# A step's products with V moved between its score matmuls, in a one-core transformer kernel

## The chip, the cores and the metric

The kernel runs on 1 core of one Trainium2 chip. The metric is the device time of one execution in microseconds; for a group of runs the median is given.

## The reference

Two layers over 1024 tokens of width 512, in float32, all in one launch. Each sublayer is added to its input after a layer norm:

```
x = x + L0_attn(norm(x))      # a linear layer whose weight is masked in blocks of 32 x 32
x = x + L0_ffn(norm(x))       # silu(x W1') * (x W3'), then W2'; 4-bit weights, hidden 1376
x = x + L1_attn(norm(x))      # 32 heads of 16, 8 heads of keys and values, no mask
x = x + L1_ffn(norm(x))       # signs of a weight, scaled by a softmax over 8 experts
```

The change touches the third line alone:

```
q = bitnet_linear(h, q_weight, q_scale)      # signs of the weight, scaled; 32 heads
k = bitnet_linear(h, k_weight, k_scale)      # 8 heads, each used by 4 heads of q
v = bitnet_linear(h, v_weight, v_scale)
scores = einsum('bhqd,bhkd->bhqk', q, k) / sqrt(16)
attn = softmax(scores, axis=-1)
out = einsum('bhqk,bhkd->bhqd', attn, v)
```

## The kernel before

**Stages.** TensorE, VectorE (DVE), ScalarE (ACT), GpSimd (POOL) and SyncE (SP, which issues the DMAs) each have a program of their own, written out in order by hand; semaphores join them. There is no planner: an engine runs its list in the order of the code. Up to about 300 us the first three stages run (masked linear layer, feed-forward, projections to Q, K and V); then come the attention and, from about 715 us, the last feed-forward in ticks of the eight token tiles.

**Units and steps.** Attention is cut into 16 units U (UNITS): one of 8 heads of keys and values, with its 4 heads of queries (REP), and one half of the tokens as queries (512, DIM columns). A unit has 8 steps s (TT), one for each tile of 128 keys. For every step and head j, one column score (score_cols, L1259) computes 128 keys x 512 queries into a PSUM bank, ScalarE takes the exponential of it into PR (L694), and weigh (L1263 to L1274) multiplies the four results of a step with V, four groups of columns of the array side by side, and adds them up over the 8 steps in PSUM bank 6.

**The maxima.** The softmax needs the maximum over all keys ahead of the exponentials. So every score is computed twice. The row scores (score_rows, L1241) of a later unit give 128 queries x 1024 keys in two halves c, one bank each, and VectorE reduces both halves at once (L965). Two rows, e = 0 and 1, are done in a step, each with its own pair of banks (2, 3 and 4, 5), which is free again when its reduction is done. After 16 rows the maxima are negated (L971, L973), transposed on TensorE in step 5 (CHAIN; maxima, L1249), copied by ScalarE (L666) and placed by DMA as two further rows of QS, so that the column scores come out with the maximum subtracted.

**The rings.** Column scores and that transpose share three banks, 0, 1 and 7 (KEYBANKS), in turns. A column score waits until the exponential three turns before it is done (key_bank_free). Without the transpose this means, for the scores of step s + 1 that are computed in step s: j = 0 waits for the exponential (s, 1), j = 1 for (s, 2), j = 2 for (s, 3), and j = 3 for (s + 1, 0). PR has two slots, by the parity of the step.

**Halves of the array.** A score contracts over 48 or 50 rows, so two fit on the array, on rows 0 to 63 and 64 to 127. By HEAD_AT the column scores j = 0 and 1 lie on the upper 64 rows and j = 2 and 3 on the lower; the row scores with e = 0 lie on the lower and those with e = 1 on the upper. One on either half can run at the same time.

**What weigh waits for.** All four exponentials of its step (L1265). In step 0 of a unit also vs_done (V of the unit copied by GpSimd, L484) and ot_done: ScalarE copies bank 6 of the unit before into OT (L699). On ScalarE that copy stands in attend at s = 1 behind the exponential of j = 0.

**The queue of Q.** QS has a ring of four slots. In each even unit from 2 to 12, VectorE finishes the values of the next pair of units (which_finite at L978 in step 0, the copy at L982 behind the reductions of step 1), ScalarE takes the high part (L640, behind the exponentials of s = 2), GpSimd the low part (L450), and SyncE issues six DMAs from QP to QS (L345). In step 4, rows(0, 0) waits for them (qs_loaded, L1381).

**Ticks.** At the end of three of the last steps (TICK_AT) TensorE runs parts of the last stage, end_tick; the first, at unit 14, step 6, is eight transposes (L1285).

Of the kernel before, what the change touches and what calls it, by code (L numbers as in the profile page):

```python
# [56 lines left out]
def build(nc, A, out):  # L57
    with ExitStack() as ctx:
        sems = {}

        def sem(name):
            if name not in sems:
                sems[name] = ctx.enter_context(nc.semaphore(name))
            return sems[name]
# [1031 lines left out]
        def _(pe):  # L1096
# [55 lines left out]
            for half in range(2):  # L1152
                h0, h1 = HALVES[half], HALVES[half + 1]
                for h in range(h0, h1):
                    par = h % 2
# [78 lines left out]
            def score_rows(n, slot, g, i, c, first):  # L1234

                b = 2 + 2 * (i % 2)
                if c == 0 and not first:
                    pe.wait_ge(sem("max_done"), n - 1)
                at = LANE * (i % LANES)
                j, qt = i // LANES // QT, i // LANES % QT  # L1240
                ins = pe.matmul(PS[:, b + c], QS[at:at + SROWS, slot, j, P * qt:P * qt + P],  # L1241
                                KS[at:at + SROWS, g, DIM * c:DIM * c + DIM], start=True, stop=True)
                if c == CH - 1:
                    ins.then_inc(sem("score_done"), 1)

            def maxima(U, par):
                pe.wait_ge(sem("nm_done"), U + 1)
                key_bank_free(pe, max_turn(U))
                pe.transpose(PS[0:2 * MAXT, key_bank(max_turn(U)), 0:P], f32(NM[:, par]).rearrange("p a e i -> p (a e i)"),  # L1249
                             ID[:]).then_inc(sem("nmt_done"), 1)  # L1250

            def score_cols(U, s, j):

                turn = key_turn(U, s, j)
                if s == 0 and j == 0:
                    pe.wait_ge(sem("m_loaded"), U * (16 * LANES) + 16 * LANES)
                key_bank_free(pe, turn)
                at = LANE * (HEAD_AT[j] % LANES)
                pe.matmul(PS[:, key_bank(turn)], KS[at:at + MROWS, U & (KVH - 1), P * s:P * s + P],  # L1259
                          QS[at:at + MROWS, U & (RING - 1), HEAD_AT[j] // LANES], start=True, stop=True).then_inc(  # L1260
                              sem("keyscore_done"), 1)

            def weigh(U, par, s, first):  # L1263

                pe.wait_ge(sem("exp_done"), U * (TT * REP) + REP * (s + 1))  # L1265
                if s == 0:
                    pe.wait_ge(sem("vs_done"), U + 1)
                    if not first:
                        pe.wait_ge(sem("ot_done"), U)
                for j in range(REP):  # L1270
                    at = 32 * HEAD_AT[j]
                    ins = pe.matmul(PS[at:at + 32, 6], VS[:, par, s], PR[:, s % 2, j], start=(s == 0),  # L1272
                                    stop=(s == TT - 1), tile_position=(0, at))
                ins.then_inc(sem("pv_done"), 1)  # L1274
# [92 lines left out]
            def attend(U, par, first, last, left):  # L1367

                for s in range(TT):
                    def cols(j):  # L1370
                        if s + 1 < TT:
                            score_cols(U, s + 1, j)
                        elif not last:
                            score_cols(U + 1, 0, j)

                    def rows(e, c):
                        i = AHEAD + 2 * s + e
                        if i < left:
                            V = U + 1 if i < MAXT else U + 2
                            if i == MAXT and c == 0:  # L1380
                                pe.wait_ge(sem("qs_loaded"), V * QS_SEM + QS_SEM)  # L1381
                            score_rows(U * MAXT + MAXT + i, V & (RING - 1), V & (KVH - 1), i % MAXT, c, False)

                    if s == CHAIN and left >= MAXT:
                        maxima(U + 1, 1 - par)
                    cols(0)
                    rows(0, 0)
                    rows(0, 1)
                    cols(1)
                    cols(2)  # L1390
                    rows(1, 0)
                    cols(3)
                    rows(1, 1)
                    weigh(U, par, s, first)
                    if isinstance(U, int) and (U, s) in TICK_AT:
                        end_tick(TICK_AT.index((U, s)))

# [20 lines left out]
            for j in range(REP):  # L1418
                score_cols(0, 0, j)
            pe.wait_ge(sem("sob_means"), 1)  # L1420
            attend(0, 0, True, False, 2 * MAXT)
            attend(1, 1, False, False, 2 * MAXT)
            for U in range(2, UNITS - 2):
                attend(U, U % 2, False, False, 2 * MAXT)
# [85 lines left out]
```

## Time and profile before

| | before |
|---|---|
| median of 3 runs | 825.84 us (825.73 to 827.9) |
| the profiled execution, as timed | 830.78 us |
| its span | 829.0 us |
| TensorE matmul busy | 712.0 us (86%) |
| TensorE weight loads busy | 419.2 us (51%) |
| VectorE busy | 614.2 us (74%) |
| ScalarE busy | 394.5 us (48%) |
| GpSimd busy | 167.9 us (20%) |

The shares are means over stages with different limits, so they don't tell what a step of the attention waits for; that takes a timeline of one step, in which the start of each instruction is set beside the end of what it waits for. Matmuls are pipelined and their ends are modelled, so distances between their starts are the safer reading.

### The profile page before, as it was taken

To read this page: it belongs to the slowest core of one execution; us is meant where nothing else is said; L and a number is where in the kernel's file an instruction comes from. 1 tells how busy PE (TensorE), PEld (TensorE's weight loads), DVE (VectorE), ACT (ScalarE), POOL (GpSimd) and SP (SyncE) were. 2 spreads that over 40 slices of the span, in tenths; PEclk is the share of its full clock that TensorE was granted. 3 is DMA by queue.
4 is the path that set the end of the run, shared out by engine and by line. 5 is a ranking of instruction groups with operands and counts; after the bars stand their busy time and mean duration, and the time that the engine had idled before them with its cause. 6 is when DMAs were issued, how large, how long until landed. Compare 5 with 4: busy or idle time off the path is not lost.

```text
span 829.0 us, 10351 instructions
## 1 busy us (share of the span) xinstructions
PE 712.0 (86%) x3658; PEld 419.2 (51%) x3658; DVE 614.2 (74%) x855; ACT 394.5 (48%) x751; POOL 167.9 (20%) x158
## 2 busy tenths in 40 slices
PE   3889989999999539998998989889897998877876
PEld 2767768878788413333333333333332333456654
DVE  6998786177776537798896878879787971689983
ACT  2433332023312203587785877767686887522321
POOL 3442331032111400220200202020020000133452
PEclk9989999999999855699997999989899999966879
DMA  9613433021000990000101000010100000000001
GB/s 293 133 44 92 125 102 89 1 80 47 1 1 7 125 195 11 10 21 9 37 2 40 2 21 19 15 26 2 40 2 21 20 2 1 1 1 0 1 38 64
DMA packets 19062, 36.04 MB, mean 43 GB/s; under 512 B 4264, under 2 KB 5544, under 8 KB 18504
## 3 DMA queue, kind: packets, MB, share of 16 engines
q1 hardware_dynamic: 19016, 35.43, 17.8%
q8 instruction: 29, 0.48, 0.2%
q14 instruction: 17, 0.14, 0.1%
HBM read 23.39 MB, written 2.10 MB: 31 GB/s over the span
## 4 chain that ended last, share of the span: by engine, by line
PE 50%; DVE 21%; ACT 10%; issue 6%; DMA 5%; POOL 4%; SPq 3%; POOLq 0%; DVEq 0%; ACTq 0%
PE PS L1272 14%; PE PS L1259 14%; ACT sb_PR L694 7%; DMA sb_QS<-sb_QP 5%; PE PS L1111 4%; PE PS L1112 4%; PE PS L1113 4%; PE PS L1241 3%; SPq L345 3%; DVE sb_MX L965 2%; DVE sb_W2F L841 2%; DVE sb_XN L787 2%; PE PS L1297 2%; PE PS L1298 1%; DVE sb_XE L1046 1%
## 5 line engine op out<-in xcount | busy, mean ns | idle before, releaser
L965 DVE TENSOR_REDUCE sb_MX<-PS 128x1 f32<-128x1024 f32 x256 | 302.2, 1219 | 85.1 <-PE PS L1241 85.0
L694 ACT ACTIVATE sb_PR<-PS 128x512 f32<-128x512 f32 x512 | 266.6, 603 | 78.0 <-PE PS L1259 78.0
L1241 PE MATMUL PS<-sb_KS,sb_QS 48*128 48x512 f32 x512 | 207.9, 504 | 34.1 <-DMA sb_QS<-sb_QP 30.8
L1259 PE MATMUL PS<-sb_QS,sb_KS 50*128 50x512 f32 x512 | 195.5, 471 | 26.1 <-ACT sb_PR L694 19.1
L1259 PEld LDWEIGHTS PS<-sb_QS,sb_KS 50*128 50x128 f32 x512 | 89.4, 196 | 175.0 <-ACT sb_PR L694 144.9
L1272 PE MATMUL PS<-sb_PR,sb_VS 128*32 128x512 f32 x1024 | 144.9, 639 | 1.2
L1241 PEld LDWEIGHTS PS<-sb_KS,sb_QS 48*128 48x128 f32 x512 | 91.9, 207 | 57.5 <-issue 22.0
L1111 PE MATMUL PS<-sb_XNH,sb_WH 128*128 128x512 f32 x176 | 70.4, 400 | 7.2 <-POOL sb_WL L422 5.6
L1112 PE MATMUL PS<-sb_XNL,sb_WH 128*128 128x512 f32 x176 | 69.3, 394 | 0.0
L1113 PE MATMUL PS<-sb_XNH,sb_WL 128*128 128x512 f32 x176 | 69.2, 393 | 0.0
L450 POOL TENSOR_TENSOR sb_QP<-sb_YP,sb_QP 128x512 fp32r<-128x512 f32 x8 | 10.3, 1284 | 170.5 <-ACT sb_QP L640 170.5
L1111 PEld LDWEIGHTS PS<-sb_XNH,sb_WH 128*128 128x128 f32 x176 | 33.6, 191 | 16.9 <-POOL sb_WL L422 7.7
L422 POOL TENSOR_TENSOR sb_WL<-sb_WF,sb_WH 128x1024 fp32r<-128x1024 f32 x11 | 26.1, 2375 | 76.1 <-ACT sb_WH L561 76.1
L1272 PEld LDWEIGHTS PS<-sb_PR,sb_VS 128*32 128x32 f32 x1024 | 20.9, 109 | 36.1 <-ACT sb_PR L694 24.0
L1113 PEld LDWEIGHTS PS<-sb_XNH,sb_WL 128*128 128x128 f32 x176 | 33.5, 190 | 7.1
L1112 PEld LDWEIGHTS PS<-sb_XNL,sb_WH 128*128 128x128 f32 x176 | 33.6, 191 | 6.8
L410 POOL TENSOR_TENSOR sb_RSTD<-sb_MV,sb_NHALF 128x1 f32<-128x1 f32 (+2 forms) x26 | 15.3, 587 | 99.7 <-DVE sb_MV L919 37.0
L515 POOL TENSOR_TENSOR sb_EL<-sb_EF,sb_EH 128x512 fp32r<-128x512 f32 x16 | 21.6, 1348 | 67.8 <-ACT sb_EH L683 67.8
L1111 PE MATMUL PS<-sb_W2H,sb_HH 128*128 128x512 f32 x88 | 34.8, 396 | 0.0
L484 POOL COPY sb_VS<-sb_V 128x128 f32 (+1 forms) x16 | 4.7, 291 | 148.0 <-PE PS L1272 145.7
L1113 PE MATMUL PS<-sb_W2H,sb_HL 128*128 128x512 f32 x88 | 34.3, 390 | 0.0
L1112 PE MATMUL PS<-sb_W2L,sb_HH 128*128 128x512 f32 x88 | 34.3, 390 | 0.0
(185 smaller groups left out, 1018.1 us busy)
## 6 DMA issues: line engine op xcount, KB each, us to landing
sb_QS<-sb_QP SPq DMA_DIRECT2D x96, 64.0 KB, 2.2
sb_P<-in_p SPq DMA_DIRECT2D x22, 256.0 KB, 2.8
sb_S<-in_s SPq DMA_DIRECT2D x22, 256.0 KB, 4.1
sb_KS<-sb_KP SPq DMA_DIRECT2D x12, 256.0 KB, 12.4
sb_S<-in_s SPq DMA_DIRECT2D x44, 64.0 KB, 2.6
sb_X<-in_x SPq DMA_DIRECT2D x4, 512.0 KB, 8.9
out<-sb_ZO SPq DMA_DIRECT2D x8, 256.0 KB, 2.0
sb_RAW<-in_wqkv SPq DMA_DIRECT2D x6, 256.0 KB, 4.8
```

The lines of the kernel that those rows point to most:

```text
L345: sp.dma_start(f32(QS[at:at + HD, slot]), f32(QP[of:of + 32, Q_PART[r]])).then_inc(sem("qs_loaded"), 16)
L422: pool.tensor_tensor(WL[:, par], WF[:].rearrange("p (w k) o -> p w k o", w=2), f32(WH[:, par]), ALU.subtract).then_inc(sem("wl_done"), 1)
L515: pool.tensor_tensor(EL[:, kind, t % 2], EF[:, kind, t % 2], f32(EH[:, kind, t % 2]), ALU.subtract).then_inc(sem(f"le{kind}_done"), 1)
L694: act.activation(PR[:, s % 2, j], PS[:, key_bank(key_turn(U, s, j))], ACT.Exp, scale=float(HD) ** -0.5).then_inc(sem("exp_done"), 1)
L787: ins = dve.tensor_scalar(dst[:, C], src[:, C], MV[:, t, 0:1], RSTD[:, t:t + 1], ALU.subtract, ALU.mult)
L965: dve.tensor_reduce(MX[:, par, i % LANES, i // LANES:i // LANES + 1], PS[:, b:b + 2], mybir.AxisListType.XY, ALU.max).then_inc(sem("max_do ...
L1111: pe.matmul(dst, stat[0], mov[0], start=first, stop=False)
L1112: pe.matmul(dst, stat[0], mov[1], start=False, stop=False)
L1113: return pe.matmul(dst, stat[1], mov[0], start=False, stop=last)
L1241: ins = pe.matmul(PS[:, b + c], QS[at:at + SROWS, slot, j, P * qt:P * qt + P], KS[at:at + SROWS, g, DIM * c:DIM * c + DIM], start=True, st ...
L1259: pe.matmul(PS[:, key_bank(turn)], KS[at:at + MROWS, U & (KVH - 1), P * s:P * s + P], QS[at:at + MROWS, U & (RING - 1), HEAD_AT[j] // LANE ...
L1272: ins = pe.matmul(PS[at:at + 32, 6], VS[:, par, s], PR[:, s % 2, j], start=(s == 0), stop=(s == TT - 1), tile_position=(0, at))
```

## The change

Within a step s of attend, weigh (the products with V) moves from the end of the eight score matmuls to their middle, behind the first four. The second column score, cols(1), moves ahead of rows(0, 1). Nothing is added or removed, and no other engine's program is touched.

```diff
                         maxima(U + 1, 1 - par)
                     cols(0)
                     rows(0, 0)
+                    cols(1)
                     rows(0, 1)
-                    cols(1)
+                    weigh(U, par, s, first)
                     cols(2)
                     rows(1, 0)
                     cols(3)
                     rows(1, 1)
-                    weigh(U, par, s, first)
                     if isinstance(U, int) and (U, s) in TICK_AT:
                         end_tick(TICK_AT.index((U, s)))
```

## Rows read from the trace of the kernel before

**Rows 1.** The page: chain by line; groups as busy us, mean ns | idle.
```profile
PE PS L1272 14%; PE PS L1259 14%; ACT sb_PR L694 7%; DMA sb_QS<-sb_QP 5%; PE PS L1111 4%; PE PS L1112 4%; PE PS L1113 4%; PE PS L1241 3%; SPq L345 3%; DVE sb_MX L965 2%; DVE sb_W2F L841 2%; DVE sb_XN L787 2%; PE PS L1297 2%; PE PS L1298 1%; DVE sb_XE L1046 1%
...
L965 DVE TENSOR_REDUCE sb_MX<-PS 128x1 f32<-128x1024 f32 x256 | 302.2, 1219 | 85.1 <-PE PS L1241 85.0
L694 ACT ACTIVATE sb_PR<-PS 128x512 f32<-128x512 f32 x512 | 266.6, 603 | 78.0 <-PE PS L1259 78.0
```

**Rows 2.** Timeline of a plain step: start us, us, what, [idle before <-releaser].
```profile
510.43 0.50 PE L1259 MATMUL PS<-sb_QS,sb_KS 50*128 50x512 f32 x1
...
510.76 0.39 PE L1259 MATMUL PS<-sb_QS,sb_KS 50*128 50x512 f32 x1
510.76 0.39 PE L1241 MATMUL PS<-sb_KS,sb_QS 48*128 48x512 f32 x1
...
510.96 2.06 ACT L694 ACTIVATE sb_PR<-PS 128x512 f32<-128x512 f32 x4 [0.54 <-PE PS L1259]
511.00 0.40 PE L1259 MATMUL PS<-sb_QS,sb_KS 50*128 50x512 f32 x1
...
511.19 2.36 DVE L965 TENSOR_REDUCE sb_MX<-PS 128x1 f32<-128x1024 f32 x2 [0.24 <-PE PS L1241]
...
511.61 0.49 PE L1259 MATMUL PS<-sb_QS,sb_KS 50*128 50x512 f32 x1
...
512.03 1.06 PE L1272 MATMUL PS<-sb_PR,sb_VS 128*32 128x512 f32 x8
...
513.03 0.49 PE L1259 MATMUL PS<-sb_QS,sb_KS 50*128 50x512 f32 x1
```

**Rows 3.** Timeline, step 0 of a unit: exponential, copy to OT, products with V.
```profile
505.59 0.60 ACT L694 ACTIVATE sb_PR<-PS 128x512 f32<-128x512 f32 x1 [0.54 <-PE PS L1259]
...
506.08 0.59 ACT L699 ACTIVATE sb_OT<-PS 128x512 f32<-128x512 f32 x1
...
506.82 1.07 PE L1272 MATMUL PS<-sb_PR,sb_VS 128*32 128x512 f32 x8
```

**Rows 4.** Timeline, products with V on both sides of the transpose of step 5.
```profile
517.23 1.06 PE L1272 MATMUL PS<-sb_PR,sb_VS 128*32 128x512 f32 x8
...
520.05 1.07 PE L1272 MATMUL PS<-sb_PR,sb_VS 128*32 128x512 f32 x8
```

**Rows 5.** Timeline, steps 1 to 4 of an even unit (unit 10).
```profile
578.46 1.06 PE L1272 MATMUL PS<-sb_PR,sb_VS 128*32 128x512 f32 x8
...
579.89 0.73 DVE L982 COPY_PREDICATED sb_YP<-sb_FIN,sb_YC 128x512 f32<-128x512 int32 x1
...
580.72 0.63 ACT L640 ACTIVATE sb_QP<-sb_YP 128x512 fp32r<-128x512 f32 x1 [1.28 <-DVE sb_YP L982]
581.25 2.04 ACT L694 ACTIVATE sb_PR<-PS 128x512 f32<-128x512 f32 x4
...
582.32 1.06 PE L1272 MATMUL PS<-sb_PR,sb_VS 128*32 128x512 f32 x8
...
588.23 0.50 PE L1241 MATMUL PS<-sb_KS,sb_QS 48*128 48x512 f32 x1 [1.81 <-DMA sb_QS<-sb_QP]
...
589.37 1.37 PE L1272 MATMUL PS<-sb_PR,sb_VS 128*32 128x512 f32 x8
```

**Rows 6.** The chain in order of time: the transposes of the first tick.
```profile
688.16 1.02 PE PS L1285 x8
```

**Rows 7.** Stretches: us, PE PEld DVE ACT POOL busy (count), PEclk, DMA share, GB/s.
```profile
506.10:527.30 21.20, 20.02 (x130) 7.88 (x129) 19.36 (x20) 17.27 (x36) 3.96 (x4) 1.00 0.01 2
575.10:601.70 26.60, 22.78 (x130) 8.53 (x129) 19.80 (x20) 17.90 (x36) 2.23 (x4) 0.87 0.13 31
581.90:585.90 4.00, 3.79 (x26) 1.23 (x26) 3.04 (x3) 3.44 (x7) 1.09 (x2) 1.00 0.21 49
589.40:593.20 3.80, 3.80 (x19) 1.34 (x18) 2.90 (x3) 2.85 (x7) 0.00 (x0) 0.58 0.03 6
...
391.00:396.00 5.00, 4.59 (x22) 1.62 (x26) 2.64 (x4) 3.41 (x8) 1.51 (x2) 0.66 0.22 52
```

## The prediction

> **What bounds the kernel now.** Start with the page's costliest groups and its chain [rows 1]. From about 338 us to 715 us the kernel runs attention: 16 units of 8 steps, both counted from 0. The two largest lines of the chain are the products with V (L1272) and the column scores (L1259), 14% of the span each, and the exponentials (L694) come third. A large share on the chain doesn't yet say what a step waits for, so the second view is the timeline of one step [rows 2]. There a step lasts 513.03 - 510.43 = 2.60 us, though its VectorE work is 2.36 us and its ScalarE work 2.06 us. Neither fills it. I name four pairs of score matmuls, each one column score and one row half that start together: P1, P2, P3, P4, and W for the products with V. The order is now P1 P2 P3 P4 W. What ends the step is a loop, read from [rows 2]:
> - W to P1 of the next step: 513.03 - 512.03 = 1.00 us
> - P1 to its exponential e0: 510.96 - 510.43 = 0.53 us
> - e0 to P4, which waits for it by the bank ring: 511.61 - 510.96 = 0.65 us (0.60 us of exponential [rows 1] and 0.05 us of signal)
> - P4 to W: 512.03 - 511.61 = 0.42 us.
>
> The sum is 2.60 us, the step exactly. W itself waits for nothing there: its four exponentials have ended when P1 of its step starts (510.96 + 2.06 is 513.02, P1 is at 513.03), long before it. The distance from the last exponential to its W is the slack that the old order has.
>
> **Part 1, the order inside a pair.** In the old code the second pair is rows(0, 1), cols(1), in the new one cols(1), rows(0, 1). Both already start at the same time, 510.76 us [rows 2], as the members of the other three pairs do. So this part removes and adds nothing: 0 us. If the second pair came late by 0.1 us, the slack of 0.44 us behind it (below) would cover it.
>
> **Part 2, W between P2 and P3: a plain step.** W still waits for all four exponentials of its own step (L1265). The columns for e2 and e3 are now queued on TensorE behind the W before. A new loop closes:
> - W to P3, the first pair behind it: 1.00 us, as W to P1 now
> - P3 to e2: 0.53 us, as P1 to e0 now, both being first after W
> - e2 to e3: four take 2.06 us and one takes 0.60 us, so they start (2.06 - 0.60)/3 = 0.487 us apart
> - e3 until it has ended: 0.60 us
> - its end to W: not in the trace for a plain step. The ends are 0.05 us (e0 to P4, a wait of the same form, [rows 2]) and 0.15 us (W itself behind the copy to OT, which ends at 506.08 + 0.59 = 506.67 for a W at 506.82, [rows 3]). The second has more waits to pass, the first is another instruction; I take 0.09 us.
>
> The sum is 2.71 us (2.67 to 2.77), 0.11 us more than now. Nothing else is later than that: TensorE alone would need 1.00 + 0.33 (P3 to P4) + 0.24 + 0.24 + 0.42 = 2.23 us, so P2 is issued 0.44 us before W may start. VectorE has a loop too. From W: P4 at 1.33 us, its reduction 0.43 us later (as 511.19 - 510.76) at 1.76, the next pair's reduction 1.14 us behind it (2.36 us for two less 1.22 us for one [rows 1, 2]) at 2.90, its end and signal at 4.17, where P1 two steps on may start, and W 0.24 + 0.42 us later at 4.83: 2.42 us a step. It is not the bound. 128 steps x 0.11 us = **+14 us** (9 to 22).
>
> **Part 3, the first step of a unit.** There W also waits for ot_done: ScalarE copies the old bank 6 into OT only behind exponential e0 of the next step (L699). Now that copy lies beside P3 and P4 and W starts at 506.82, a step of 2.76 us, 0.16 us over the plain one [rows 3]. In the new order, counted from the W before: e3 starts at 1.00 + 0.53 + 0.487 = 2.02 us, the next e0 at 2.50 us, the copy at 2.99 us, its end is at 3.58 us and W at 3.72 us. And e2, e3 of the next step stand behind that W, so nothing makes it good: 3.72 - 2.71 = 1.01 us against 0.16 us. 15 units x 0.85 us = **+13 us** (12 to 14).
>
> **Part 4, step 5, with the transpose of the maxima.** It takes a turn of the bank ring, so P2 of this step must wait for e3, the one that W waits for. Then W starts P2 to W, 0.42 us, later than in a plain step. Now the transpose costs 520.05 - 517.23 - 2.60 = 0.22 us [rows 4]. 15 x 0.20 us = **+3 us** (0 to 4).
>
> **Part 5, even units, where Q is split and loaded.** In units 2, 4, ... 12 the VectorE copy (L982), ScalarE's part (L640), GpSimd's and six DMAs of SyncE form a chain, and rows(0, 0) of step 4 waits for the DMA. No queue of it is reordered; what changes is when its inputs come. Now the W to W times are 582.32 - 578.46 = 3.86 us and, over two steps, 589.37 - 582.32 = 7.05 us: 1.26 + 1.85 = 3.11 us over plain [rows 5]. In the new order, from W of step 1: P4 at 1.33, reduction at 1.76, the copy 1.14 us later at 2.90, ScalarE's part another 0.83 us later (580.72 - 579.89) at 3.73. Behind it e0 at 4.26 (581.25 - 580.72), e3 at 5.72, W of step 3 at 6.41, where two plain steps would be 5.42: 0.99 us. The DMA lands 588.23 - 580.72 = 7.51 us behind ScalarE's part, at 11.24; P2 0.33 us later and W 0.42 us after that at 11.99, where a plain step would have 9.12: 2.87 us. Together 3.86 us, 0.75 us more than now. 6 units x 0.75 us = **+4.5 us** (2 to 7).
>
> **Part 6, the end ticks.** Three of them stand behind a step. Now they lie between W and P1 on the loop, at 1.02 us for the first [rows 6]. In the new order they follow P4, and 0.44 us of each lies in TensorE's slack: 3 x 0.44 = **-1.3 us**.
>
> The Trainium skill bears on it: TensorE: Matmul & The Clock Gate, section The HAM clock gate, says that the gate sets the clock by how busy TensorE was lately. By that rule alone every one of the 15 pauses could drop the clock, which is the rival of the clock below; the trace agrees with it behind the stall of 1.81 us and at 391 us, and not at 581.9 us.
>
> **Sum.** 14 + 13 + 3 + 4.5 - 1.3 + 6 = **+39 us**. The profiled execution's 829.0 us of span (830.78 us as timed) becomes 868 us (870). The median of the runs without the profile is 825.84 us, 4.9 us below the profiled one, and I set the sum on it: 825.84 + 39 = **865 us**.
>
> **Rivals.**
> 1. TensorE fills its pause (faster). The old order lets TensorE wait 0.37 us before P4 (0.61 us against 0.24 us [rows 2]); if P1 and P2 ahead of W decouple the loops, the step falls to VectorE's 2.36 us. The point from which it decides: e3 must have ended 0.35 us earlier than the five terms of part 2 say. Parts 3 to 6 stay: -0.24 x 128 = -31, + 13 + 3 + 4.5 - 1.3 = -11 us, **815 us**. For it: ScalarE idles 0.54 us a step. Against it: every term of the loop is a measured one. Chance 0.02. Half way, at VectorE's loop of 2.42 us, it is -23 + 19 = -4 us (822 us): 0.02.
> 2. The pauses keep the clock down (slower still). Every unit start is followed by a drop at 2.3 us, 15 in place of 3: +28 us on the forecast, **893 us**. For it: the pause of the first even unit. Against it: the one at 580 us, which is as long and left the clock at 1.00. Chance 0.12.
> 3. Only the unit starts pay. If P3 hands over to e2 in the 0.43 us of the second pair (510.76 to the reduction at 511.19 [rows 2]) and not in the 0.53 us of a first one, the loop is 2.61 us and plain steps cost nothing; with that and no clock drop, parts 2 and 7 fall away: 13 + 3 + 4.5 - 1.3 = +19 us, **845 us**. Chance 0.10.
> 4. The change does not do what it says. For the pairing that is so: each pair held one column score and one row half before (part 1). For the move of W it can't be, as W's place in TensorE's queue is what the queue runs. As no measurable change at all it gets 0.02 (826 us).
>
> **How the numbers follow.** The forecast has 0.72 and its own bounds: low, without drops, 9 + 12 + 0 + 2 - 1.3 = +22 us (848 us); high, with 7 drops of 2 us, 22 + 14 + 4 + 7 - 1.3 + 14 = +60 us (886 us). The range takes in most of rival 3: 847 to 885 us, some 8 in 10. A measurement of this kernel can tell 0.3% (2.5 us) from no change; by the cases, faster 0.04, within it 0.02, slower 0.94.
>
> **What would show it.** Plain steps W to W of 2.67 to 2.77 us with ScalarE idle just before e2, not before e0; TensorE idle before W, waiting for L694; unit starts of 3.7 us with W behind L699; step 5 at 3.1 us; even units with a DMA stall near 3 us; the clean unit at about 23.1 us against 21.20 us. A plain step under 2.60 us, or a W that does not wait for L694, would prove the loop wrong; a clean unit with a granted clock under 1.00 would move weight to rival 2.

## The result, and the profile after

| | before | after |
|---|---|---|
| median of the runs | 826.87 us (4 runs) | 875.45 us (4 runs, 874.36 to 878.71) |
| profiled execution, as timed | 830.78 us | 875.48 us |
| its span | 829.0 us | 873.7 us |

The ratio is 1.058, with a 95% interval of 1.0524 to 1.0636. By the medians the change makes the kernel slower by 48.6 us. Between the two profiled executions it is 44.7 us of span; the one of the kernel before took 3.9 us more than the median of its runs here, the one of the changed kernel did not. What follows explains the 44.7 us.

The page of the changed kernel, its groups as busy us, mean ns | idle before, releaser. They answer to [rows 1].

```profile
PE PS L1272 16%; PE PS L1259 15%; ACT sb_PR L694 7%; DMA sb_QS<-sb_QP 4%; PE PS L1111 4%; PE PS L1112 4%; PE PS L1113 4%; PE PS L1241 3%; SPq L345 2%; DVE sb_W2F L841 2%; DVE sb_XN L787 2%; PE PS L1297 2%; PE PS L1298 1%; DVE sb_MX L965 1%; DVE sb_XE L1046 1%
...
L965 DVE TENSOR_REDUCE sb_MX<-PS 128x1 f32<-128x1024 f32 x256 | 304.8, 1221 | 116.7 <-PE PS L1241 115.8
L694 ACT ACTIVATE sb_PR<-PS 128x512 f32<-128x512 f32 x512 | 268.9, 601 | 131.3 <-PE PS L1259 131.3
...
L1272 PE MATMUL PS<-sb_PR,sb_VS 128*32 128x512 f32 x1024 | 155.4, 682 | 16.8 <-ACT sb_OT L699 15.9
```

A reduction and an exponential cost what they did. ScalarE's idle time ahead of its exponentials grew from 78.0 to 131.3 us. A wait that was not among the large ones before stands at the products with V: 15.9 us for the copy to OT (L699), which is 15 unit starts at 1.06 us.

The timeline of a plain step (start us, us, what, [idle before <-releaser]) answers to [rows 2]; between its two products with V lie P3, P4, P1 and P2, in this order.

```profile
580.22 1.07 PE L1272 MATMUL PS<-sb_PR,sb_VS 128*32 128x512 f32 x8
581.21 0.50 PE L1259 MATMUL PS<-sb_QS,sb_KS 50*128 50x512 f32 x1
...
581.55 0.39 PE L1259 MATMUL PS<-sb_QS,sb_KS 50*128 50x512 f32 x1
...
581.75 2.07 ACT L694 ACTIVATE sb_PR<-PS 128x512 f32<-128x512 f32 x4 [0.60 <-PE PS L1259]
581.78 0.40 PE L1259 MATMUL PS<-sb_QS,sb_KS 50*128 50x512 f32 x1
...
582.01 2.36 DVE L965 TENSOR_REDUCE sb_MX<-PS 128x1 f32<-128x1024 f32 x2 [0.31 <-PE PS L1241]
582.40 0.49 PE L1259 MATMUL PS<-sb_QS,sb_KS 50*128 50x512 f32 x1
...
582.88 1.06 PE L1272 MATMUL PS<-sb_PR,sb_VS 128*32 128x512 f32 x8
```

The step is 582.88 - 580.22 = 2.66 us (2.67 us in most). ScalarE now idles ahead of e2, the first of the four exponentials at 581.75, which waits for P3. Its second, e3, starts 0.49 us later and ends at 582.84; W starts 0.04 us after that. P2, at 582.40, is issued when e2 ends (581.75 + 0.60 + 0.05), by the bank ring.

The timeline of a unit start answers to [rows 3].

```profile
593.98 1.06 PE L1272 MATMUL PS<-sb_PR,sb_VS 128*32 128x512 f32 x8
...
595.51 1.58 ACT L694 ACTIVATE sb_PR<-PS 128x512 f32<-128x512 f32 x3 [0.61 <-PE PS L1259]
...
596.96 0.62 ACT L699 ACTIVATE sb_OT<-PS 128x512 f32<-128x512 f32 x1
...
597.44 0.63 ACT L694 ACTIVATE sb_PR<-PS 128x512 f32<-128x512 f32 x1
...
597.72 0.64 PE L1272 MATMUL PS<-sb_PR,sb_VS 128*32 128x512 f32 x4 [1.05 <-ACT sb_OT L699]
```

From W to W it takes 3.74 us. Three exponentials (e2, e3 and the next e0) stand ahead of the copy, and W behind it, as the prediction has it.

Of the even units, unit 10 answers to [rows 5]: W of step 1, the chain of Q, the stall of step 4.

```profile
600.39 1.06 PE L1272 MATMUL PS<-sb_PR,sb_VS 128*32 128x512 f32 x8
...
603.33 0.75 DVE L982 COPY_PREDICATED sb_YP<-sb_FIN,sb_YC 128x512 f32<-128x512 int32 x1
...
604.17 0.63 ACT L640 ACTIVATE sb_QP<-sb_YP 128x512 fp32r<-128x512 f32 x1 [1.17 <-DVE sb_YP L982]
...
606.80 1.06 PE L1272 MATMUL PS<-sb_PR,sb_VS 128*32 128x512 f32 x8
...
611.69 0.49 PE L1241 MATMUL PS<-sb_KS,sb_QS 48*128 48x512 f32 x1 [2.92 <-DMA sb_QS<-sb_QP]
...
612.42 1.93 PE L1272 MATMUL PS<-sb_PR,sb_VS 128*32 128x512 f32 x8
```

W of step 3 comes 606.80 - 600.39 = 6.41 us after that of step 1, W of step 4 another 5.62 us later. Behind it the products take 1.93 us in place of 1.06 us: in that stretch (612.42 to 614.35 us) the granted clock is 0.50, which is 1.2 GHz.

The granted clock by stretches (us, then busy us of PE, PEld, DVE, ACT, POOL with their counts, PEclk, DMA share, GB/s) answers to [rows 7]: unit 13, units 2, 10, 11 and 4, and unit 15, the last; then a part of unit 15.

```profile
681.10:703.90 22.80, 20.42 (x133) 7.72 (x129) 19.18 (x19) 17.21 (x34) 0.30 (x1) 1.00 0.01 1
384.20:415.50 31.30, 26.17 (x133) 8.83 (x129) 20.33 (x20) 17.88 (x35) 4.15 (x5) 0.78 0.11 26
598.10:626.20 28.10, 22.48 (x133) 7.82 (x129) 20.39 (x20) 17.84 (x35) 4.21 (x5) 0.93 0.13 29
626.20:650.20 24.00, 21.99 (x133) 8.18 (x129) 19.27 (x19) 17.22 (x34) 2.01 (x3) 0.93 0.01 1
438.40:469.40 31.00, 27.49 (x133) 9.31 (x129) 20.30 (x20) 17.87 (x35) 4.17 (x5) 0.73 0.11 26
727.40:759.70 32.30, 30.12 (x118) 12.63 (x114) 8.24 (x16) 15.90 (x30) 3.08 (x3) 0.62 0.00 1
...
728.20:752.20 24.00, 23.22 (x73) 9.92 (x74) 1.32 (x3) 10.58 (x20) 1.27 (x1) 0.50 0.00 1
```

A clean unit, without the DMA chain of Q and without a drop of the clock, is 22.8 us at a clock of 1.00. Unit 11, which has no DMA chain, lost 1.1 us behind its unit start (0.93). Even units take from 28.0 to 31.3 us. And the last unit, where no row scores are left, takes 32.3 us at 0.62: for 24.0 us of it the granted clock stayed at 0.50, though TensorE was busy for 23.22 us of them. That is the part I had not seen.

One more wait belongs to the change. In the last step of the last unit no scores are left to compute. In the old order its products with V therefore follow those of the step before at once (16 in 2.11 us); in the new order they still wait for the exponentials of e2 and e3, whose scores stand behind the W before. The timeline of the kernel before:

```profile
715.47 2.11 PE L1272 MATMUL PS<-sb_PR,sb_VS 128*32 128x512 f32 x16
```

And that of the changed kernel:

```profile
756.66 1.06 PE L1272 MATMUL PS<-sb_PR,sb_VS 128*32 128x512 f32 x8
...
759.32 1.93 PE L1272 MATMUL PS<-sb_PR,sb_VS 128*32 128x512 f32 x8 [0.94 <-ACT sb_PR L694]
```

**Where the 44.7 us come from**, by distances from W to W in the two traces:

| term | before | after | count | us |
|---|---|---|---|---|
| plain step | 2.605 | 2.67 | 128 | +8 |
| unit start, over a plain step | 0.155 | 1.07 | 15 | +14 |
| step 5, over a plain step | 0.22 | 0.42 | 15 | +3 |
| waits of an even unit, over plain steps | 3.09 | 4.01 | 6 | +5.5 |
| end ticks | 1.02 | 0.67 (first) | 3 | -1 |
| last step of the last unit | 1.05 | 2.66 | 1 | +1.6 |
| the rest, 44.7 less the above | | | | +14 |

The rest is the clock, and it can be placed. Without a clock loss an even unit would take 22.84 + 4.01 = 26.85 us after, and 21.21 + 3.09 = 24.30 us before. The six of them took 19.3 us more than that after (31.32, 31.05, 27.98, 31.07, 28.04, 30.95) and 12.8 us before (24.33, 28.11, 26.60, 26.59, 26.61, 26.35): +6.5 us. Units 7 and 11 lost 1.1 us each. The last unit lost some 9.5 us after and 1.5 us before: +8 us. Together that is 17 us. Some 3 us of that come back outside these units: the first W comes 3.7 us earlier (338.11 us against 341.85 us; about 1 us of it, as 512.03 - 511.00 in [rows 2], is W's place ahead of P3 and P4), step 1 of the first unit took 1.1 us longer before (3.71 us), and the stage behind the attention 1.9 us longer after.

### The profile page after: what moved, and what is told of

Its sections match the earlier page's. It is cut to its first block, busy times and chain, and to the rows that moved or that the text cites. A ratio compares the mean times of both kernels' runs of the same rounds, so it can differ in the third digit from the quotient of the medians.

```text
span 873.7 us, 10351 instructions
## 1 busy us (share of the span) xinstructions
PE 739.1 (85%) x3658; PEld 418.4 (48%) x3658; DVE 616.7 (71%) x855; ACT 394.2 (45%) x751; POOL 168.5 (19%) x158
## 4 chain that ended last, share of the span: by engine, by line
PE 52%; DVE 20%; ACT 11%; issue 5%; DMA 5%; POOL 4%; SPq 3%; POOLq 0%; DVEq 0%; ACTq 0%
PE PS L1272 16%; PE PS L1259 15%; ACT sb_PR L694 7%; DMA sb_QS<-sb_QP 4%; PE PS L1111 4%; PE PS L1112 4%; PE PS L1113 4%; PE PS L1241 3%; SPq L345 2%; DVE sb_W2F L841 2%; DVE sb_XN L787 2%; PE PS L1297 2%; PE PS L1298 1%; DVE sb_MX L965 1%; DVE sb_XE L1046 1%
## 5 line engine op out<-in xcount | busy, mean ns | idle before, releaser
L694 ACT ACTIVATE sb_PR<-PS 128x512 f32<-128x512 f32 x512 | 268.9, 601 | 131.3 <-PE PS L1259 131.3
L1241 PE MATMUL PS<-sb_KS,sb_QS 48*128 48x512 f32 x512 | 219.6, 512 | 39.1 <-DMA sb_QS<-sb_QP 35.8
L1259 PE MATMUL PS<-sb_QS,sb_KS 50*128 50x512 f32 x512 | 208.8, 490 | 20.7 <-ACT sb_PR L694 14.0
L1259 PEld LDWEIGHTS PS<-sb_QS,sb_KS 50*128 50x128 f32 x512 | 92.2, 203 | 199.1 <-ACT sb_PR L694 148.0
L1272 PE MATMUL PS<-sb_PR,sb_VS 128*32 128x512 f32 x1024 | 155.4, 682 | 16.8 <-ACT sb_OT L699 15.9
L1241 PEld LDWEIGHTS PS<-sb_KS,sb_QS 48*128 48x128 f32 x512 | 94.0, 209 | 62.3 <-issue 22.0
```

Source lines behind the costliest of these rows:

```text
L694: act.activation(PR[:, s % 2, j], PS[:, key_bank(key_turn(U, s, j))], ACT.Exp, scale=float(HD) ** -0.5).then_inc(sem("exp_done"), 1)
```

## The experiments

**The order inside the pairs alone.** The kernel before, with the changed kernel's pairs and the products with V back at the end:

```diff
                     rows(0, 0)
-                    rows(0, 1)
                     cols(1)
+                    rows(0, 1)
                     cols(2)
```

> The kernel before with the second pair in the new order (cols(1), then rows(0, 1)) and the products with V (W) back at the end of the step. Theory, part 1 of the prediction: each pair already ran side by side, so 826.9 us, within 0.3% of before, plain step 2.60 us. Rival, the new order inside a pair carries part of the loss (an upper-half matmul right behind an upper-half one): a plain step of up to 2.67 us, +0.07 x 128 = +9 us, 836 us.

Measured: 829.5 us against 830.36 us, ratio 0.999 (0.996 to 1.0019), plain step 2.605 us. The whole loss belongs to the place of W.

**W one pair earlier and one pair later.** These two test the way of writing down the loops, since it gives each of the two kernels another bound. (The remarks behind # in this cut and the later ones are not in the code.)

```diff
                     cols(0)
                     rows(0, 0)
+                    weigh(U, par, s, first)      # earlier: P1 W P2 P3 P4
                     cols(1)
                     rows(0, 1)
-                    weigh(U, par, s, first)
                     cols(2)
                     rows(1, 0)
+                    weigh(U, par, s, first)      # later, in a kernel of its own: P1 P2 P3 W P4
                     cols(3)
```

> The changed kernel with W one pair earlier: P1 W P2 P3 P4. Theory, each exponential whose columns stand behind W lengthens the loop by one exponential: W to P2 1.00, to e1 0.53, e1 to e3 2 x 0.487, e3 0.60, signal 0.05: a plain step of 3.15 us, 0.48 us more than the changed kernel, some 910 to 920 us in all. Rival, the loss of the change is only that W's two switches now stand amid the score matmuls or that TensorE runs at a lower clock: a plain step near 2.67 us, 870 to 880 us.

Measured in one run: 939.21 us, some 20 us over what was expected; 3.27 us a plain step. In the last unit, where there are no row scores, the step is 3.15 us, as this timeline of its products with V shows:

```profile
816.11 1.07 PE L1272 MATMUL PS<-sb_PR,sb_VS 128*32 128x512 f32 x8
819.26 1.06 PE L1272 MATMUL PS<-sb_PR,sb_VS 128*32 128x512 f32 x8 [0.49 <-ACT sb_PR L694]
822.42 1.08 PE L1272 MATMUL PS<-sb_PR,sb_VS 128*32 128x512 f32 x4 [1.43 <-ACT sb_PR L694]
```

So ScalarE's loop is 3.15 us to the hundredth, the one further exponential behind W adding 0.48 us. With row scores VectorE's loop is longer still, as a plain step with rows(0, 0) between its two W shows:

```profile
627.85 1.07 PE L1272 MATMUL PS<-sb_PR,sb_VS 128*32 128x512 f32 x8
...
630.69 0.49 PE L1241 MATMUL PS<-sb_KS,sb_QS 48*128 48x512 f32 x1 [0.17 <-DVE sb_MX L965]
631.11 1.07 PE L1272 MATMUL PS<-sb_PR,sb_VS 128*32 128x512 f32 x8
```

W parts the two halves rows(0, 0) and rows(0, 1), and their bank pair is filled only after it. That I had not expected for this kernel, only for the next.

> The changed kernel with W one pair later: P1 P2 P3 W P4. The ScalarE loop alone would be short here: W to P4 1.00, to e3 0.53, e3 0.60, signal 0.05 = 2.18 us, and over P3, which also waits for e3, 2.60 us. Theory, with VectorE's loop: the two row halves of e = 1 are now parted by W, so from W: P4 1.00, its reduction 0.43 to 0.53, its end 1.22, signal 0.06, P3 of the next step which needs the banks, W 0.42 behind: a plain step of 3.13 to 3.23 us, some 890 to 900 us. Rival, only ScalarE's loop counts: 2.60 us a step, 835 us.

Measured in one run: 911.63 us, some 12 us over what was expected; 3.27 us a plain step. The timeline of one, W, rows(1, 0) of P3, and W:

```profile
501.88 1.07 PE L1272 MATMUL PS<-sb_PR,sb_VS 128*32 128x512 f32 x8
...
503.41 2.06 ACT L694 ACTIVATE sb_PR<-PS 128x512 f32<-128x512 f32 x4 [1.01 <-PE PS L1259]
503.45 2.35 DVE L965 TENSOR_REDUCE sb_MX<-PS 128x1 f32<-128x1024 f32 x2 [0.87 <-PE PS L1241]
...
504.73 0.49 PE L1241 MATMUL PS<-sb_KS,sb_QS 48*128 48x512 f32 x1 [0.17 <-DVE sb_MX L965]
505.15 1.06 PE L1272 MATMUL PS<-sb_PR,sb_VS 128*32 128x512 f32 x8
```

rows(1, 0) waits for VectorE (503.45 + 1.22 + 0.06 = 504.73) and W stands 0.42 us behind it. In the last unit, without row scores, the same order takes 2.60 to 2.61 us a step. Both loops are there, and the longer one rules: 1.57 us to the reduction (0.57 us more than W to P4), in place of the 1.43 to 1.53 us that I had put.

**The copy to OT earlier.** On ScalarE alone, with TensorE as in the changed kernel:

```diff
-                        if s == 1 and j == 0 and not first:
+                        if s == 0 and j == 1 and not first:
                             act.wait_ge(sem("pv_done"), U * TT)
                             act.activation(OT[:, U - 1], PS[:, 6], ACT.Copy)...
```

> The changed kernel (875.5 us), with ScalarE's copy of bank 6 into OT moved from behind exponential (step 1, j = 0) to behind exponential (step 0, j = 1). Theory: the unit start is a chain W -> P3 -> e2, e3 -> next e0 -> copy -> W of 3.74 us; with the copy in ScalarE's idle time ahead of e2 it starts 1.06 + 0.05 us behind W and delays e2 by 0.16 us, so the unit start is 2.83 us, 15 x 0.91 = 14 us less, and the low clock that followed some unit starts (second steps of 3.8 us) goes with it, another 5 us: 857 us, plain step unchanged at 2.67 us. Rival, the pause at the unit start belongs to something else that W waits for there (vs_done of GpSimd): 875 us, unit start still 3.7 us.

Measured: 849.74 us, ratio to before 1.0238 (1.0184 to 1.0292), 7 us better than expected. The unit start is 2.76 us. ScalarE's copy now starts in its idle time and e2 right behind it:

```profile
617.72 0.60 ACT L699 ACTIVATE sb_OT<-PS 128x512 f32<-128x512 f32 x1 [0.21 <-PE PS L1272]
...
618.21 2.06 ACT L694 ACTIVATE sb_PR<-PS 128x512 f32<-128x512 f32 x4
```

15 x 0.98 = 14.7 us are the waits, and the last unit, in which nothing else was changed, fell from 32.3 us at a clock of 0.62 to 22.8 us at 1.00:

```profile
714.50:737.30 22.80, 20.52 (x115) 8.75 (x115) 7.09 (x15) 16.76 (x33) 2.41 (x3) 1.00 0.00 1
```

The last unit varies by itself: in a later kernel (ten further matmuls in the stalls, below), in which it and its unit start of 3.74 us are those of the changed kernel, it took 25.8 us at 0.87:

```profile
734.50:760.30 25.80, 23.03 (x114) 10.21 (x114) 7.99 (x16) 16.24 (x31) 3.07 (x3) 0.87 0.00 1
```

Still, the drops of the clock behind the unit starts go with the pauses there. In the changed kernel step 1 was longer than 2.67 us in six of 15 units (3.81 to 3.83 us in units 4, 7, 8, 11 and 12, 3.02 us in unit 15). In the three kernels with the early copy and the new order (this one and two further on), at a unit start of 2.76 us, that happened in none of 45. The length of the pause alone doesn't decide it, though: with W one pair earlier the unit start is 4.23 us, and step 1 was at its full-clock length in all 15 units. The edit gives back 22.5 of the 44.7 us of span. What it doesn't give back is the clock loss of the even units: theirs is 21 us over the waits (28.95, 30.33, 28.97, 28.94, 28.99 and 29.82 us, where the waits alone make 25.8 us), as large as in the changed kernel. So that part does not come from the unit starts. It goes with the longer stall of step 4; that the longer stall is its reason is argued, not shown.

The same edit on the kernel before tells whether the early place is simply better.

> The kernel before with the early copy into OT (behind exponential (step 0, j = 1)), the same edit that took 0.98 us from each unit start of the changed kernel. Theory: in the old order e2 and e3 of step 0 stand ready ahead of W of the unit before, so ScalarE has no idle time there; the copy waits for that W (start + 1.06 + 0.05), then e2 at 1.60, e3 at 2.08, e0 at 2.57 us in place of 1.53 us, and the unit start becomes 2.60 + 1.04 = 3.64 to 3.73 us in place of 2.76 us: 15 x 0.9 to 1.0 = +14 us, with some loss of clock 840 to 850 us. Rival, the early copy is the better place in either order: 826 us or less.

Measured: 846.53 us beside 833.51 us of the kernel before on the same chip, one run each; the unit start rises from 2.76 to 3.68 or 3.69 us:

```profile
509.90 1.07 PE L1272 MATMUL PS<-sb_PR,sb_VS 128*32 128x512 f32 x8
...
511.04 0.60 ACT L699 ACTIVATE sb_OT<-PS 128x512 f32<-128x512 f32 x1 [1.12 <-PE PS L1272]
...
511.53 3.04 ACT L694 ACTIVATE sb_PR<-PS 128x512 f32<-128x512 f32 x6
...
513.59 1.06 PE L1272 MATMUL PS<-sb_PR,sb_VS 128*32 128x512 f32 x8
```

In the old order ScalarE would have gone on with e2 there; now it waits 1.12 us for W of the unit before. The two places fit one order each, and part 3 was a loss of the pairing of W's place and the copy's place, not of either.

**TensorE kept busy in its pauses.** To measure the clock by itself, further score matmuls are put where TensorE waits. They write banks that the real row scores overwrite, so the results stay the same; each takes 0.24 us at 2.4 GHz (as 511.00 - 510.76 in [rows 2]).

```diff
+            def fill(U, bank, free, count):
+                pe.wait_ge(sem("max_done"), free)
+                at = 0 if bank == 2 else LANE
+                V = U + 1
+                for k in range(count):
+                    pe.matmul(PS[:, bank + k % 2], QS[at:at + SROWS, V & (RING - 1), 0, 0:P],
+                              KS[at:at + SROWS, V & (KVH - 1), 0:DIM], start=True, stop=True)
...
+                            if i == MAXT and c == 0 and par == 0 and U >= 2:
+                                fill(U, 2, U * MAXT + MAXT + i - 1, 10)      # 6 in the kernel before
                             if i == MAXT and c == 0:
                                 pe.wait_ge(sem("qs_loaded"), V * QS_SEM + QS_SEM)
...
                     rows(0, 1)
+                    if s == 0 and not first and not last:             # in this kernel alone
+                        fill(U, 4, U * MAXT + MAXT + AHEAD, 5)
                     weigh(U, par, s, first)
```

> The changed kernel with ten such matmuls in the stall of step 4 of the even units and five behind P2 of each unit start, ahead of W's wait. The waits themselves stay (unit start 3.74 us, stall step 5.6 us). Theory, part 7 with its true size: the clock costs the changed kernel some 20 us in the six even units (28.0 to 31.3 us where the waits make 26.9) and 6 us in second steps of 3.8 us: 875 - 26 = 849 us. Rival, the clock is no large term and the size that was missed lies in waits: 870 us or more.

Measured: 866.94 us, ratio 1.0434 (1.0361 to 1.0508). The five matmuls at the unit starts were misplaced: they waited for a reduction that ends 3.0 us after W, and made each unit start but the last 4.43 us, 14 x 0.69 = 9.7 us of new wait. That the kernel is still 6.7 us of span faster leaves 16 us for the clock. Some 4 us of them lie behind the attention, where nothing was changed, so the further matmuls account for 12 us at most. Unit 8, which took 31.07 us at 0.73 in the changed kernel:

```profile
548.60:576.10 27.50, 24.37 (x145) 10.12 (x144) 20.36 (x20) 17.84 (x35) 4.14 (x5) 1.00 0.13 30
```

26.8 us and the 0.69 us of its unit start, at full clock.

> The changed kernel with the ten further score matmuls in the stall of step 4 of the even units alone (those at the unit starts waited for VectorE and held W back by 0.69 us each, 4.43 us in place of 3.74 us). Theory: unit starts 3.74 us again; even units that fell to the low clock behind the stall come to 26.9 us where the clock was full ahead of it; 10 to 20 us under the changed kernel's 875 us, 855 to 865 us. Rival, the clock costs less than 5 us of it: 870 us or more.

Measured: 873.3 us, ratio 1.0528 (1.046 to 1.0596): nearly nothing. Here the clock was low in four of the six even units (4, 6, 8, 12) before the stall was reached, behind the pauses of the unit start and of step 2 (steps of 3.8 us ahead of the stall, where the waits alone make 2.67), and then the further matmuls run at half the speed. In units 2 and 10 it was full up to the stall and fell all the same, although the stall was filled. The rival has the number right. But it is not that the clock costs little, as unit 8 of the previous kernel and units 4 and 8 of the next show.

> The changed kernel with the early copy into OT (849.7 us) and ten such matmuls in the stall of step 4 of the even units. Theory: six even units fall from some 29.3 to 25.9 us: 20 us less, 830 us, about the time of the kernel before; what stays is the plain step of 2.67 us (8 us), step 5 (3 us) and the longer wait for Q (6 us). Rival, clock not set by idling: 850 us.

Measured: 846.94 us, in runs from 836.45 to 854.08; the profiled one has a span of 841.3 us. Its units 4 and 8, the same program:

```profile
433.50:459.30 25.80, 23.21 (x141) 9.46 (x139) 20.35 (x21) 17.82 (x36) 2.54 (x5) 1.00 0.14 32
531.70:563.10 31.40, 30.03 (x141) 12.07 (x139) 20.34 (x21) 17.87 (x36) 2.54 (x5) 0.73 0.11 26
```

25.8 us is the waits alone; 31.4 us is what the clock makes of it when it falls ahead of the stall and the filling matmuls themselves take twice as long. Expected were 830 us. The early copy alone had 849.05 to 853.03 us, inside the range of these runs, so no gain is shown.

> The kernel before with six further score matmuls (0.24 us each, written to a free bank that the real ones overwrite) on TensorE in the stall of step 4 of the units 2, 4, ... 12, ahead of its wait for the DMA of Q. Theory: the low clock behind that stall is set by TensorE's idling in it; even units took 24.3 to 28.1 us where their waits alone make 24.3, in all 13 us over six units, so 814 to 820 us, and a granted clock of 1.00 behind the stalls. Rival, the clock falls for another reason (or the even unit's time is the DMA chain's): 827 us or, if the matmuls delay the real ones, a little more.

Measured: 826.49 us against 828.85 us, ratio 0.9949 (0.9902 to 0.9996). That is 2 to 4 us, where 9 to 15 us were expected. The profiled execution took 837.76 us, the slowest of nine, so its trace shows how the gain is lost and not the usual case: units 2 and 4 took 24.3 us, the units 8, 10 and 12 29.9 us, with step 3 at 3.5 us, so the clock had fallen in the pause of step 2. The next two fill that too:

```diff
                     rows(1, 0)
+                    if s == 2 and par == 0 and 2 <= U < UNITS - 2:
+                        fill(U, 4, 0, 5)      # 3 in the changed kernel; no wait, one bank
                     cols(3)
```

> The kernel before with six such matmuls in the stall of step 4 and five in the pause of step 2 of the units 2, 4, ... 12 (ahead of P4, to the half of the array and the bank that rows(1, 1) takes next). Theory: where the stall's matmuls alone did not help, the clock had already fallen in the pause of step 2 (steps of 3.4 to 3.5 us behind it); with both filled all six even units take 24.3 us: 815 us, 1.5% under before. Rival, the clock falls there all the same and the matmuls, at half the clock, hold the real ones back: 827 us or more.

Measured: 822.24 us against 829.52 us, ratio 0.9902 (0.9869 to 0.9935). This is 1% faster than the kernel before and half of the gain that was expected. Unit 8 and unit 4 of the profiled execution (827.63 us, the slowest of six):

```profile
530.10:554.40 24.30, 22.60 (x142) 9.66 (x142) 19.81 (x20) 17.91 (x36) 2.42 (x4) 1.00 0.14 34
430.50:459.60 29.10, 26.48 (x140) 10.75 (x140) 19.84 (x20) 17.92 (x36) 2.41 (x4) 0.82 0.12 28
```

Units 2, 8 and 10 are at 24.3 us, unit 12 at 25.5 us, 4 and 6 still at 28.0 to 29.1 us: filled or not, a stall can still end at a low clock.

> The changed kernel with the early copy into OT, ten such matmuls in the stall of step 4 and three in the pause of step 2. Theory: clean units 21.87 us as before it, all six even units 25.9 us; against the kernel before with two fills only the plain step (8 us), step 5 (3 us) and the longer wait for Q (6 us) are left: 832 us, some 17 us over it. Rival, the placement of W keeps the clock low in other places: 845 us or more.

Measured: 844.57 us, ratio 1.0193 (1.0153 to 1.0234): three even units at 25.8 us, the others at 28.4 to 30.3 us. The forecast of 832 us missed; the rival's 845 us is nearly the number. By the medians that is 22 us over the kernel before with two fills, where waits alone were to make 17 us; between the two profiled executions it is 16.4 us of span.

Over the four kernels with the new order and filled stalls, 10 of 24 stalls were followed by a step 5 at its length at full clock (3.09 to 3.10 us). Without the filling it was none of 12, in the changed kernel and the one with the early copy. So the pause of TensorE has a part in what brings the clock down, and it isn't the whole.

## Why the prediction was right or wrong

The forecast was +39 us, 865 us in a range of 847 to 885 us; measured were 875.45 us, +48.6 us by the medians and +44.7 us between the two traces. The direction and the mechanism of the waits hold. Two terms were mis-sized in opposite directions, part 2 by 6 us too high and part 7 by about 10 us too low, and one small term was missing. That the sum came nearer than its parts is in part luck.

- **Part 1** held: 0 us, shown by the kernel with the pairs alone.
- **Part 2**, the loop W, P3, e2, e3, W, is there in each link, and the trace has ScalarE idle before e2, not before e0. The step is 2.67 us, not 2.71: the last link, from the end of e3 to W, measured 0.04 to 0.05 us, the lower of the two bounds. I had taken 0.09 us between them. The nearest row was the one with a wait of the same form, and it was the right one. The term is 8 us, not 14.
- A statement in it was wrong: that TensorE has 0.44 us of slack behind P2. I had counted TensorE's work alone; P2 also waits for e2 by the bank ring and is issued 0.48 us before W, where 0.42 us are needed. The slack behind P2 is 0.06 us. TensorE's other slack lies ahead of P2, 582.40 - 581.78 - 0.24 = 0.38 us. It cost nothing in the plain step.
- **Part 3** held: the unit start is 3.74 us against 3.72 us, and 15 of them make 14 us against 13 us. The kernel with the copy moved shows that it is this copy.
- **Part 4** held: 0.42 us over a plain step, +3 us.
- **Part 5** held in size and form: 6.41 us to W of step 3 (6.41 predicted) and then 5.62 us (5.58 predicted); +5.5 us against +4.5 us.
- **Part 6** held in sign: the first tick costs 0.67 us in place of 1.02 us, 0.35 us less, which is the slack ahead of P2 and not the 0.44 us. What the sum leaves out is the last step of the last unit, +1.6 us.
- **Part 7**, the clock, is the term that failed: +6 us predicted, 17 us in the units of the attention, +14 us by the rest. A pause at the unit start is sometimes followed by 1.2 GHz, as it says, but in six of 15 units and not in three. In units 7 and 11 such a drop cost 1.1 us, less than the 2 us that I had taken from a clean recovery of the old kernel; in the last unit it stayed for 24 us and cost some 9.5 us. These three make 10 us, and they go away with the early copy. The other 6.5 us lie in the even units, for which I had put nothing: part 5 counts the longer stall of Q as a wait alone, and with the early copy, without any pause at a unit start, the clock costs these units as much as it does with those pauses.
- **Rival 1** (TensorE fills its pause) fell; no step went under 2.66 us. **Rival 3** fell as well: P3 hands over to e2 in 0.54 us (581.21 to 581.75). **Rival 2**, priced at 893 us, +28 us on the forecast, names the drops that came at the unit starts, but not every unit start had one: six of 15 did, and its sign, a unit without the chain of Q at a clock under 1.00, showed in units 7 and 11.

What stays open is when the clock falls, as longer pauses at the unit starts brought no drop with W one pair earlier. Executions of one program differ in it (the early copy with the filled stall ran from 836 to 854 us). Also open is why it stayed low for 24 us in the last unit, and what brings it down in a stall that is filled.

## What to carry to other kernels

Moving a consumer earlier in an in-order queue puts what stood ahead of it behind it: write down the loop through each engine that then closes over it, link by link from the rows, before looking at how idle the moved engine is. Here that gave the kinds of step that it was written down for to 0.05 us (the last step of the last unit was left out), while "TensorE waits 0.37 us a step, so there is room" pointed the wrong way. A copy that another engine does "somewhere in its queue" has to be placed anew when the work that frees or needs its buffer moves.

## What the runs showed of the hardware

- A pause of TensorE of about 1 us (1.05 us before W at a unit start) was followed by steps at 1.2 GHz in six of 15 units; without it, at a unit start of 2.76 us, in none of 45. Yet with W one pair earlier, at unit starts of 4.23 us, no unit had such a step 1, so the length of the pause alone does not set it.
- The time at 1.2 GHz can be far longer than the pause ahead of it. In the last unit of the changed kernel the granted clock stayed at 0.50 for 24.0 us, in which TensorE was busy for 23.22 us. The same unit with the same code around it took 25.8 us at 0.87 in another kernel.
- Further matmuls in TensorE's waits, whose results nobody reads, made the kernel before 1% faster (822.24 us, ratio 0.9869 to 0.9935). Where the clock was already low they ran at half speed and delayed the real ones (31.4 us in place of 25.8 us for a unit of the same program).
- In a pair of a column score and a row score on different halves of the array, the order of the two makes no difference that can be measured (ratio 0.999, 0.996 to 1.0019).
